# Far keys of three query tiles made by one-hot products instead of by indirect loads, in the sparse attention of a two-layer kernel

## The chip, the core and the metric

The kernel runs on one core of a Trainium2 chip. The metric is the device time of one execution in microseconds (us), from the first to the last instruction of the core. The median of the runs is the time of a version.

## What is computed

Two layers, each an attention and a feed-forward part, over 2048 tokens of 128 features. The change lies in the attention of the second layer. Cut to what matters there:

```python
# x: [2048, 128] after a layer norm; 8 heads, latent key of 32 numbers, rotated key of 32 numbers
c_kv = x @ W_dkv                                   # latent of each token, [2048, 32]
I = sum_h idx_w[h] * relu(q_i[h] @ k_i.T)          # index scores of 4 heads, [2048, 2048]
I = where(local, inf, where(causal, -inf, I))      # the 64 nearest keys are always taken
_, idx = top_k(I, 96)                              # so 64 near keys and 32 far keys per query
key_c, value = (c_kv @ W_uk)[idx], (c_kv @ W_uv)[idx]
key_r = pope((x @ W_kr)[idx], angles_k)            # pope: softplus, then a rotation
scores = (query_c @ key_c + query_r @ key_r) * scale
out = softmax(scores) @ value @ W_out
```

Each query has its own 32 far keys. A far key is a row of 64 float32 numbers: 32 of the latent and 32 that are rotated later.

## The kernel before

Tokens are cut into 16 tiles of 128 queries. `projections1` makes a table `key_table` in device memory, with one row of 64 numbers for each token, and ranks the index scores of the first three tiles. `selected_attention` does the rest. It is one program without phases. A list, `schedule`, is written slot by slot by `selected_schedule`, and every engine walks through the same list and does its own share of each entry. A slot stands for one group of 16 queries (8 groups to a tile, 128 groups in all), in a pipeline: the score of one group, the maximum of the group before it, the exponential of the one before that, and so on. Slots are numbered from 0 to 137. The maximum (`max`) of group n stands in slot n + 4, so tile t is in the maximum stage from slot 8t + 4 on.

The entries that matter here:

- `idx`, `relu`, `sum`: index scores of a later tile, on TensorE, ScalarE and VectorE (DVE).
- `rank`: rounds of top-8, index and replace on DVE, for the 32 far places of a later tile. They are spread over slots 1 to 108 by cost. The last step of a tile writes its places to `placeT` and raises `place_ready`. Six place buffers (`PLACES`) rotate.
- Pool's list is apart from the schedule. It has one indirect load for each of the 32 far ranks of a tile (16 in tile 0), 496 in all: 128 rows, one for each partition, into `far`. There are four `far` buffers (`RING`). So before the loads of tile t Pool waits until the weighted sum over tile t - 4 is done (`ctx_full`, raised by the `ctx` entries on TensorE; the second `ctx` of tile c stands in slot 8c + 16).
- `keys`: DVE rotates half a tile of far keys, in place. `keys` of tile t, first half, stands at the end of slot 8t, and second half at the end of slot 8t + 4. Before it DVE waits for the loads of that half. From slot 109 on DVE has no ranking left.
- `far`, `q`, `p`, `y`: the four things that TensorE puts into the two `turn` banks of PSUM. `far` and `p` and `q` are transposes, which ScalarE copies out; `y` is the output product, which DVE adds to `x`.
- `exp`, `norm`, `den`, `max`: the softmax on ScalarE and DVE.

What makes an engine wait is the order of its own share of the list: each engine works strictly in it.

## Time and profile before

| | |
|---|---|
| median of three runs | 2267.05 us |
| the three runs | 2263.79, 2267.05 and 2666.24 us |
| span of the profiled execution | 2263.8 us |
| time of the profiled execution itself | 2263.79 us |
| mean granted TensorE clock | 0.939 of full speed |
| `selected_attention` | from about 1579 us to the last DVE add of the attention at 2216.4 us |
| indirect loads issued by Pool | 496, of which 40 in `projections1` |

Times in a row of the profile are us from the start of the span. "Busy" counts from the start of an instruction to its modelled end, so on TensorE it includes what a matmul waits inside the pipeline. The granted clock is 1.00 at 2.4 GHz and 0.50 at 1.2 GHz. PE is TensorE, PEld its weight loads, ACT is ScalarE, POOL is GpSimd.

### The profile page before, as it was taken

What the parts mean: (1) busy time and instruction counts of PE and PEld (TensorE: products, weight loads), DVE (VectorE), ACT (ScalarE), POOL (GpSimd) and SP (SyncE); (2) the same over time, 40 slices, a digit from 0 to 9 for tenths busy, and PEclk for the clock granted to TensorE, in tenths of its full rate; (3) what the DMA queues carried; (4) which work ended last, traced back from release to release, by engine and by line L of the source; (5) the groups of instructions that cost most, each with busy time, mean ns of one, the idle gap of its engine ahead of it and who ended that gap; (6) DMA issues with size and microseconds to landing.
All of it is one profiled execution on the core that took longest, in us unless ns stands there. A gap on an engine that the chain in (4) does not pass through costs nothing. (4 is left out here: it accounts for less than half of the span.)

```text
span 2263.8 us, 56900 instructions
## 1 busy us (share of the span) xinstructions
PE 2100.6 (93%) x22674; PEld 1263.2 (56%) x22674; DVE 1789.1 (79%) x3457; ACT 1732.0 (77%) x3507; POOL 1828.5 (81%) x1239
## 2 busy tenths in 40 slices
PE   5899999999999999999999989986999899988878
PEld 1466666666666666666666646652454444444444
DVE  7788888888888888888888658978868986887214
ACT  5798898998989988988989945657566775775543
POOL 4899999999999999999999945627777777777720
PEclk9999999999999999999999989978579996999878
DMA  4000000000000000000000000111211111111101
GB/s 153 1 2 2 2 2 2 2 2 2 2 2 2 2 2 2 2 2 2 2 2 2 2 15 23 39 39 27 52 38 32 38 33 38 31 38 36 39 10 37
DMA packets 44688, 43.19 MB, mean 19 GB/s; under 512 B 21312, under 2 KB 33424, under 8 KB 44176
## 3 DMA queue, kind: packets, MB, share of 16 engines
q1 hardware_dynamic: 28560, 23.35, 3.6%
q0 software_dynamic: 15872, 16.28, 3.1%
q8 instruction: 178, 2.92, 0.5%
q14 instruction: 78, 0.64, 0.1%
HBM read 33.83 MB, written 1.57 MB: 16 GB/s over the span
## 5 line engine op out<-in xcount | busy, mean ns | idle before, releaser
L380 POOL TENSOR_TENSOR probs_lo<-probs,probs_hi 128x1024 f16<-128x1024 f32 x512 | 1076.7, 2129 | 43.0 <-ACT probs L430 42.6
L494 DVE TENSOR_REDUCE part_max<-aux 128x1 f32<-128x512 f32 x1024 | 677.9, 687 | 91.0 <-PE aux L568 86.7
L429 ACT ACTIVATE probs_hi<-scores 128x512 f16<-128x512 f32 x1024 | 630.2, 615 | 134.6 <-PE scores L601 117.3
L430 ACT ACTIVATE probs<-scores 128x512 f32<-128x512 f32 x1024 | 636.6, 622 | 0.0
L1622 POOL DMA_INDIRECT far<-key_table,placeT x456 | 451.9, 991 | 142.9 <-issue 138.7
L617 PE MATMUL acc<-v,probs_hi 128*128 128x65 f16 x4096 | 451.1, 193 | 2.3 <-POOL probs_lo L380 2.3
L619 PE MATMUL acc<-v,probs_hi 128*128 128x64 f16 x4096 | 452.3, 195 | 0.0
L621 PE MATMUL acc<-v,probs_lo 128*128 128x65 f16 x4096 | 450.6, 192 | 0.0
L617 PEld LDWEIGHTS acc<-v,probs_hi 128*128 128x128 f16 x4096 | 382.5, 96 | 82.6 <-POOL probs_lo L380 2.5
L619 PEld LDWEIGHTS acc<-v,probs_hi 128*128 128x128 f16 x4096 | 380.0, 97 | 75.5
L568 PE MATMUL aux<-k_a,q_a 128*128 128x512 f16 x1024 | 392.1, 383 | 5.2 <-DVE roped L480 2.1
L600 PE MATMUL scores<-q_a,k_a 128*128 128x512 f16 x1024 | 388.9, 380 | 6.6 <-ACT probs L430 6.5
L601 PE MATMUL scores<-q_b,k_b 65*128 65x512 f16 x1024 | 390.0, 381 | 0.0
L621 PEld LDWEIGHTS acc<-v,probs_lo 128*128 128x128 f16 x4096 | 381.6, 99 | 0.0
L601 PEld LDWEIGHTS scores<-q_b,k_b 65*128 65x128 f16 x1024 | 100.1, 98 | 112.6 <-issue 0.5
L568 PEld LDWEIGHTS aux<-k_a,q_a 128*128 128x128 f16 x1024 | 100.1, 98 | 83.1 <-DVE part_max L494 13.8
L600 PEld LDWEIGHTS scores<-q_a,k_a 128*128 128x128 f16 x1024 | 100.4, 98 | 81.5 <-ACT probs L430 26.0
L851 POOL TENSOR_TENSOR e_hid_lo<-e_hid,e_hid_hi 128x512 f16<-128x512 f32 x64 | 74.3, 1162 | 61.3 <-ACT e_hid_hi L803 61.3
L472 DVE TENSOR_TENSOR rope_term<-aux,cos 128x512 f32<-128x512 f32 x128 | 88.5, 691 | 26.4 <-PE aux L551 23.4
L1786 DVE SCALAR_TENSOR_TENSOR space<-space,idx_w 128x512 f32<-128x512 f32 (+4 forms) x111 | 72.8, 656 | 44.0 <-ACT space L1675 40.7
L1876 PE MATMUL a_score<-near_keys,qT 64*128 64x256 f32 x256 | 103.6, 489 | 0.0
L480 DVE TENSOR_TENSOR roped<-aux,rope_term 128x512 f32<-128x512 f32 x128 | 88.6, 692 | 17.6 <-DVE aux L475 1.0
(329 smaller groups left out, 3935.5 us busy)
## 6 DMA issues: line engine op xcount, KB each, us to landing
far<-key_table,placeT POOLq DMA_INDIRECT x496, 2.4
qT<-qT SPq DMA_DIRECT2D x16, 256.0 KB, 2.9
e_w<-in_e_w SPq DMA_DIRECT2D x48, 64.0 KB, 1.9
x<-in_x SPq DMA_DIRECT2D x4, 256.0 KB, 3.9
cos<-in_cos SPq DMA_DIRECT2D x1, 1024.0 KB, 6.8
sin<-in_sin SPq DMA_DIRECT2D x1, 1024.0 KB, 8.9
e_w<-in_e_w SPq DMA_DIRECT2D x2, 512.0 KB, 3.9
out<-x SPq DMA_DIRECT2D x4, 256.0 KB, 2.7
```

Of the source, the lines that this page charges most:

```text
L380: pool.tensor_tensor(probs_lo[:, slot], probs[:, wide], probs_hi[:, slot], ALU.subtract).then_inc(low_ready, 1)
L429: act.activation(probs_hi[:, slot, i], bank, ACT.Exp, scale=float(DH0) ** -0.5)
L430: act.activation(probs[:, wide, i], bank, ACT.Exp, scale=float(DH0) ** -0.5).then_inc(probs_ready, 1)
L494: dve.tensor_reduce(part_max[g % 2][:, n % QT, n // QT:n // QT + 1], bank, AX.X, ALU.max).then_inc(aux_free, 1)
L568: ins = pe.matmul(bank, qa[g % QRING][:, t * P:(t + 1) * P], ka[h % 2][:, c * CH:(c + 1) * CH], start=True, stop=True)
L600: pe.matmul(out, ka[h % 2][:, keys], qa[g % QRING][:], start=True, stop=False)
L601: pe.matmul(out, kb[h % 2][:, keys], qb[g % QRING][:], start=False, stop=True).then_inc(scores_ready, 1)
L617: pe.matmul(out, probs_hi[:, n % SLOTS, i, queries], high, start=(kt == 0 and t == 0), stop=False, skip_group_check=True)
L619: pe.matmul(out[:, 0:DH0], probs_hi[:, n % SLOTS, i, queries], low, start=False, stop=False, skip_group_check=True)
L621: ins = pe.matmul(out, probs_lo[:, n % SLOTS, i, queries], high, start=False, stop=(kt == KT0 - 1), skip_group_check=True)
L1622: pool.indirect_dma_start(far[m][:, i, :], None, keep["table"], bass.IndirectOffsetOnAxis(ap=placeT[t % PLACES][:, i:i + 1], axis=0)).then ...
L1876: pe.matmul(b[:, 0:WIN], qT[t % 2][0:KW, 0, 4 * g:4 * g + 4].rearrange("k i a h -> k (i a h)"), near[:, t * P:t * P + WIN], start=False, s ...
```

## The change

Pool no longer loads the far keys of tiles 3, 5 and 7 (`MADE`). For these, each far key is made on TensorE as a product of a one-hot matrix with the keys themselves, which lie in SBUF (`rows`).

- At the start of `selected_attention` the keys of the first 8 tiles are split into two float16 parts (`keys_split`): ScalarE writes the high part and DVE the low part. SP loads `key_id`, the number of each key.
- When a made tile is ranked, DVE copies its places as float16 in place of the transpose. SP writes them to device memory with four DMAs, waits for these, and reads them back as one row of 4096 numbers, broadcast to 128 partitions (`placeB`, 1 MB), over the first three tiles of the queries. For tile 3 it waits for the last `q` transpose of tile 2 (slot 17) before that read.
- `hot` (t, k), at the end of eight slots from slot 8t - 5 on: DVE compares 512 of these places with the key number of each partition, once for each key tile from 0 to t. That is one `tensor_scalar` of 128 x 512 in float16 for each, 4, 6 or 8 to a slot. Its results rotate through 4 tiles (tile 3) or 8 tiles (tiles 5 and 7) in `qi`, where the index queries of the first tiles were.
- `make` (t, k), one slot later: TensorE multiplies them with the high and the low part of the keys, 8 matmuls of 128 x 128 weights by 64 columns for each compared tile, into a `turn` bank, which ScalarE copies to `far`.
- `placeT` has five buffers, not six. `cap0` now lives only in `projections1`.

The other tiles go as before, and so does Pool's condition on `ctx_full`. The core of the diff:

```diff
-PLACES = 6
+PLACES = 5
+MADE = (3, 5, 7)
+MADE_AT = 1 - NG
+PER = 4
+MAKES = FAR // PER
+SPLIT = MADE[-1] + 1
...
+    made = j - 1 - MADE_AT
+    work += [("make", made // NG, made % NG)] if made // NG in MADE else []
...
+    t = (j - MADE_AT) // NG
+    work += [("hot", t, (j - MADE_AT) % NG)] if t in MADE else []
...
-    return [(t, i) for t in range(NT) for i in range(gathers(t))]
+    return [(t, i) for t in range(NT) if t not in MADE for i in range(gathers(t))]
...
+        split = sb("keys_split", [P, SPLIT, 2 * KW], F16)
+        key_id = sb("key_id", [P, SPLIT], F32)
+        placeB = QN[:, 0:3].rearrange("p t h c -> p (t h c)").bitcast(F16)[:, 0:FAR * P]
...
+        def ring_of(t):
+
+            return NIDX * (2 if t > MADE[0] else 1)
+
+        def hot_tile(t, k, kt):
+
+            e = (k * (t + 1) + kt) % ring_of(t)
+            return qi[:, e % NIDX, (e // NIDX) * CH:(e // NIDX + 1) * CH]
+
+        def wait_used(eng, t, k, kt):
+
+            if kt < t:
+                eng.wait_ge(hot_used, inner_no[t, k, kt])
+            else:
+                eng.wait_ge(turn_full, turn_no["make", t, k])
...
+                def spread_places(t):
+                    n = MADE.index(t)
+                    sp.wait_ge(place_ready, t + 1)
+                    for b in range(P // 32):
+                        sp.dma_start(dram["places"][n].rearrange("(i b r) -> b i r", i=32, b=P // 32)[b],
+                                     places16(t)[32 * b:32 * b + 32, :]).then_inc(place_out, 16)
+                    sp.wait_ge(place_out, (n + 1) * (P // 32) * 16)
+                    if n == 0:
+                        sp.wait_ge(turn_free, free_no["q", 2, 3])
+                    else:
+                        sp.wait_ge(hot_ready, hot_no[MADE[n - 1], MAKES - 1, MADE[n - 1]])
+                    sp.dma_start(placeB, dram["places"][n:n + 1].broadcast_to([P, FAR * P])).then_inc(placeB_in, 16)
+
+                sp.dma_start(key_id[:], dram["key_id"]).then_inc(key_id_in, 16)
...
+                    if t + 1 in MADE:
+                        spread_places(t + 1)
...
+                    elif kind == "make":
+                        if i == 0:
+                            if t >= RING:
+                                act.wait_ge(ctx_full, 2 * (t - RING + 1))
+                        ins = act.activation(far[t % RING][:, PER * i:PER * i + PER, :],
+                                             src[:, 0:PER * KW].rearrange("p (i k) -> p i k", i=PER), ACT.Copy)
...
+                act.activation(split[:, :, 0:KW], rows[:, 0:SPLIT, :], ACT.Copy).then_inc(high_ready, 1)
...
-                        if t >= PLACES:
-                            before = t - PLACES
+                        before = t - PLACES
+                        if before in MADE:
+                            dve.wait_ge(place_out, (MADE.index(before) + 1) * (P // 32) * 16)
+                        elif before >= 0:
                             for half in range(2):
                                 dve.wait_ge(far_in[before % RING][half], landed(before, half))
-                        dve.transpose(placeT[t % PLACES][:], place[:]).then_inc(place_ready, 1)
+                        if t in MADE:
+                            dve.tensor_copy(places16(t), place[:]).then_inc(place_ready, 1)
+                        else:
+                            dve.transpose(placeT[t % PLACES][:], place[:]).then_inc(place_ready, 1)
...
+                def hot(t, k):
+
+                    if k == 0:
+                        dve.wait_ge(placeB_in, 16 * (MADE.index(t) + 1))
+                        dve.wait_ge(idx_full, idx_no["idx", ring_of(t) - 1, len(index_chunks(ring_of(t) - 1)) * NIDX - 1])
+                    for kt in range(t + 1):
+                        o = hots.index((t, k, kt)) - hots.index((t, 0, 0))
+                        if o >= ring_of(t):
+                            wait_used(dve, *hots[hots.index((t, k, kt)) - ring_of(t)])
+                        elif k == 0 and kt == 0 and t > MADE[0]:
+                            wait_used(dve, *hots[hots.index((t, 0, 0)) - 1])
+                        dve.tensor_scalar(hot_tile(t, k, kt), placeB[:, k * CH:(k + 1) * CH], key_id[:, kt:kt + 1], None,
+                                          ALU.is_equal).then_inc(hot_ready, 1)
+
+                dve.wait_ge(high_ready, 1)
+                dve.wait_ge(key_id_in, 16)
+                dve.tensor_tensor(split[:, :, KW:], rows[:, 0:SPLIT, :], split[:, :, 0:KW], ALU.subtract
+                                  ).then_inc(split_ready, 1)
...
-                        dve.wait_ge(far_in[m][i], landed(t, i))
+                        if t in MADE:
+                            dve.wait_ge(turn_free, free_no["make", t, MAKES // 2 * (i + 1) - 1])
+                        else:
+                            dve.wait_ge(far_in[m][i], landed(t, i))
...
+                def make_keys(b, t, k):
+
+                    if k == 0:
+                        pe.wait_ge(split_ready, 1)
+                    for kt in range(t + 1):
+                        pe.wait_ge(hot_ready, hot_no[t, k, kt])
+                        for part in range(2):
+                            for i in range(PER):
+                                ins = pe.matmul(b[:, i * KW:(i + 1) * KW], hot_tile(t, k, kt)[:, i * P:(i + 1) * P],
+                                                split[:, kt, part * KW:(part + 1) * KW], start=(kt + part + i == 0),
+                                                stop=(kt == t and part == 1), skip_group_check=True)
+                        if kt < t:
+                            ins.then_inc(hot_used, 1)
+                    return ins
...
+                    if kind == "make":
+                        make_keys(b, t, i).then_inc(turn_full, 1)
+                        return
```

Three places where the order of an engine's instructions changes. First, DVE in slots 52 and 53. L1717 (L1778 after) caps the index scores of the next tile, L1816 (L1905) is `max`, L1824 (L1913) is `den`, L1786 (L1872) is `sum`, L1720 (L1781) is part of `rank`, and the four lines from L1092 are `keys`. Before:

```order
L1717 TENSOR_TENSOR space<-space,cap 128x128
L1092 TENSOR_TENSOR far_turned<-far,cos_far 128x512
L1095 TENSOR_TENSOR far_swapped<-far,sin_far 128x16x16
L1096 TENSOR_TENSOR far_swapped<-far,sin_far 128x16x16
L1098 TENSOR_TENSOR far<-far_turned,far_swapped 128x16x32
L1816 TENSOR_REDUCE biggest<-a_score 128x1
L1824 RECIPROCAL a_den<-a_den 128x1
L1786 SCALAR_TENSOR_TENSOR space<-space,idx_w 128x512
L1720 MAX a_top<-space 128x8
L1816 TENSOR_REDUCE biggest<-a_score 128x1
```

The same place on DVE after the change. L1846 is `hot`; `queries` is `placeB` and `qi` the compared tiles:

```order
L1778 TENSOR_TENSOR space<-space,cap 128x128
L1846 TENSOR_SCALAR qi<-queries,key_id 128x512 x8
L1092 TENSOR_TENSOR far_turned<-far,cos_far 128x512
L1095 TENSOR_TENSOR far_swapped<-far,sin_far 128x16x16
L1096 TENSOR_TENSOR far_swapped<-far,sin_far 128x16x16
L1098 TENSOR_TENSOR far<-far_turned,far_swapped 128x16x32
L1905 TENSOR_REDUCE biggest<-a_score 128x1
L1913 RECIPROCAL a_den<-a_den 128x1
L1872 SCALAR_TENSOR_TENSOR space<-space,idx_w 128x512
L1781 MAX a_top<-space 128x8
L1846 TENSOR_SCALAR qi<-queries,key_id 128x512 x8
L1905 TENSOR_REDUCE biggest<-a_score 128x1
```

Eight compares stand at the end of each slot, ahead of the rotation of other keys and of the next `max`.

Second, TensorE in slots 58 and 59. L1874 to L1882 (L1981 to L1989 after) are a score, L1852 (L1959) is `far`, L1848 (L1955) `q`, L1855 (L1962) `p`, L1933 and L1934 (L2040 and L2041) an `idx`. Before:

```order
L1874 MATMUL a_score<-mask,unit 128x384
L1876 MATMUL a_score<-near_keys,qT 128x256
L1882 MATMUL a_score<-farT,qT 32x128 x4
L1852 MATMUL a_turn<-ident,far 128x128 x4
L1848 MATMUL a_turn<-ident,queries 64x128 x4
L1933 MATMUL a_idx<-ki_hi,qi 128x512
L1934 MATMUL a_idx<-ki_lo,qi 128x512
L1874 MATMUL a_score<-mask,unit 128x384
L1876 MATMUL a_score<-near_keys,qT 128x256
L1882 MATMUL a_score<-farT,qT 32x128 x4
L1855 MATMUL a_turn<-ident,a_probs 128x128 x4
```

The same place on TensorE after the change, where L1925 is `make`:

```order
L1981 MATMUL a_score<-mask,unit 128x384
L1983 MATMUL a_score<-near_keys,qT 128x256
L1989 MATMUL a_score<-farT,qT 32x128 x4
L1959 MATMUL a_turn<-ident,far 128x128 x4
L1925 MATMUL a_turn<-keys_split,qi 128x64 x64
L1955 MATMUL a_turn<-ident,queries 64x128 x4
L2040 MATMUL a_idx<-ki_hi,qi 128x512
L2041 MATMUL a_idx<-ki_lo,qi 128x512
L1981 MATMUL a_score<-mask,unit 128x384
L1983 MATMUL a_score<-near_keys,qT 128x256
L1989 MATMUL a_score<-farT,qT 32x128 x4
L1925 MATMUL a_turn<-keys_split,qi 128x64 x64
```

64 small matmuls stand between the `far` transposes of a slot and its `q` or `p`.

Third, SP's queue from tile 2 on. L1606 (L1658 after) copies half of the transposed queries of a tile, L1598 (L1636) loads angles. Before:

```order
L1604 DMA mask<-in_mask 128x3072
L1606 DMA qT<-qT 64x1024 x2
L1598 DMA angle<-in_cos_q 128x64
L1598 DMA angle<-in_sin_q 128x64
L1598 DMA angle<-in_cos_near 128x64
L1598 DMA angle<-in_sin_near 128x64
```

After, with L1643 the places written out and L1650 the broadcast read of `placeB`:

```order
L1656 DMA mask<-in_mask 128x3072
L1658 DMA qT<-qT 64x1024
L1643 DMA places<-placeT 32x32 x4
L1650 DMA queries<-places 128x4096
L1658 DMA qT<-qT 64x1024
L1636 DMA angle<-in_cos_q 128x64
L1636 DMA angle<-in_sin_q 128x64
L1636 DMA angle<-in_cos_near 128x64
L1636 DMA angle<-in_sin_near 128x64
```

The query copy of tile 3 stands behind the two waits of the spread. Pool's list is the same less 96 loads: the 456 of `selected_attention` become 360.

## Rows read from the trace of the kernel before

**Rows 1.** The page's slices: tenths busy in 40 equal slices of the span.

```profile
POOL 4899999999999999999999945627777777777720
PEclk9999999999999999999999989978579996999878
```

**Rows 2.** Waits between 2083 and 2193 us: total us, times, longest.

```profile
DVE far_turned L1092 <- DMA far<-key_table,placeT: 56.5, 5, 13.3
...
POOL far L1622 <- issue: 21.0, 69, 0.3
```

**Rows 3.** Timeline of DVE, 2083 to 2172 us: start, length, operation, idle before.

```profile
2089.65 0.69 DVE L1092 TENSOR_TENSOR far_turned<-far,cos_far 128x512 f32<-128x512 f32 x1 [6.29 <-DMA far<-key_table,placeT]
...
2171.53 0.69 DVE L1092 TENSOR_TENSOR far_turned<-far,cos_far 128x512 f32<-128x512 f32 x1 [13.15 <-DMA far<-key_table,placeT]
```

**Rows 4.** Pool's loads of L1622 as a group: min/median/max ns, first and last start.

```profile
L1622 POOL DMA_INDIRECT far<-key_table,placeT x456: 938/944/1962, 1579.6 to 2169.2; - x152
...
  issue: 138.7, 455
```

**Rows 5.** Timeline of TensorE: second weighted sum of tiles 4, 5 and 6.

```profile
1810.09 1.18 PE L1899 MATMUL a_ctx<-a_probsT,far 128*32 128x32 f32 x32
...
1846.38 1.17 PE L1899 MATMUL a_ctx<-a_probsT,far 128*32 128x32 f32 x32
...
1888.32 1.92 PE L1899 MATMUL a_ctx<-a_probsT,far 128*32 128x32 f32 x32
```

**Rows 6.** Timeline of Pool, load 200 of L1622, the first of tile 8.

```profile
1838.66 0.94 POOL L1622 DMA_INDIRECT far<-key_table,placeT  x1 [0.30 <-issue]
```

**Rows 7.** Busy us of each engine in stretches, then granted clock, DMA share, GB/s.

```profile
1676.00:1714.00 38.00, 36.00 (x252) 20.12 (x248) 32.20 (x68) 23.80 (x58) 29.21 (x29) 0.82 0.16 37
1750.00:1789.00 39.00, 34.19 (x274) 18.49 (x274) 36.48 (x68) 30.34 (x69) 29.86 (x31) 1.00 0.16 38
1821.00:1863.00 42.00, 38.29 (x299) 20.28 (x297) 36.07 (x64) 32.57 (x75) 32.25 (x33) 0.98 0.16 36
2083.00:2171.50 88.50, 68.24 (x527) 38.45 (x519) 25.54 (x99) 45.20 (x105) 66.39 (x69) 0.82 0.16 37
```

**Rows 8.** Timeline of TensorE near 800 us, first attention, clock 1.00.

```profile
800.36 0.19 PE L617 MATMUL acc<-v,probs_hi 128*128 128x65 f16 x1
...
800.70 0.19 PE L621 MATMUL acc<-v,probs_lo 128*128 128x65 f16 x1
```

**Rows 9.** Groups of DVE by line and form: count, busy us, mean ns.

```profile
L98 DVE TENSOR_SCALAR e_xn<-x,mv,rstd 128x128 f32<-128x128 f32 x16 | 4.2, 341 | 0.0
...
L1349 DVE TENSOR_SCALAR softplus_u<-softplus_e 128x1024 f32<-128x1024 f32 x4 | 2.8, 688 | 1.4 <-ACT softplus_e L1258 1.4
...
L1349 DVE TENSOR_SCALAR softplus_key_u<-space 128x256 f32<-128x256 f32 x2 | 0.6, 294 | 7.6 <-ACT space L1258 7.6
```

**Rows 10.** Timeline of DVE, four one-source operations in a row.

```profile
2133.89 1.10 DVE L1765 TENSOR_SCALAR space<-x,mv,rstd 128x128 f32<-128x128 f32 x4
```

**Rows 11.** Groups of ScalarE: one kind of copy out of PSUM.

```profile
L1675 ACT ACTIVATE space<-a_idx 128x320 f32<-128x320 f32 x12 | 5.0, 433 | 0.7 <-PE a_idx L1934 0.3 <-issue 0.3
```

**Rows 12.** DMA issues of 1 MB: count, KB each, us to landing.

```profile
cos<-in_cos SPq DMA_DIRECT2D x1, 1024.0 KB, 6.8
sin<-in_sin SPq DMA_DIRECT2D x1, 1024.0 KB, 8.9
```

**Rows 13.** Timeline of ScalarE, slot 17, last query copy of tile 2.

```profile
1668.58 1.06 ACT L1636 ACTIVATE qT<-a_turn 64x512 f32<-64x512 f32 x1 [5.76 <-PE a_turn L1848]
```

**Rows 14.** Timeline of DVE, first operation of slot 20.

```profile
1678.00 0.55 DVE L1816 TENSOR_REDUCE biggest<-a_score 128x1 f32<-128x384 f32 x1
```

**Rows 15.** Timeline of Pool while DVE rotates keys (1656.95 to 1659.0 us).

```profile
1657.14 1.96 POOL L1622 DMA_INDIRECT far<-key_table,placeT  x1 [0.30 <-issue]
1659.41 0.94 POOL L1622 DMA_INDIRECT far<-key_table,placeT  x1 [0.30 <-issue]
```

More of the change, by code:

```diff
@@ L1139, in projections1 @@
             keep[n] for n in ("rows", "queries", "near_keys", "nout", "qi", "ki_hi", "ki_lo"))
-        loads = [(keep["idx_w"], "idx_w"), (keep["cap0"], "cap0"), (keep["cap"], "cap"), (cos_k, "cos_k"), (sin_k, "sin_k"),
+        loads = [(keep["idx_w"], "idx_w"), (cap0, "cap0"), (keep["cap"], "cap"), (cos_k, "cos_k"), (sin_k, "sin_k"),
                  (keep["mask"], "mask_first"), (keep["unit"], "unit"), (keep["cos_far"], "cos_far"),
@@ L1310, in first_rank @@
                     dve.wait_ge(first_summed, (NIDX - 1) * (t + 1))
-                    last, cap = (values, keep["cap0"]) if t == 0 else (values[:, index_width(t) - P:], keep["cap"])
+                    last, cap = (values, cap0) if t == 0 else (values[:, index_width(t) - P:], keep["cap"])
                     own.link(dve.tensor_tensor(last, last, cap[:], ALU.min))
@@ L1529, in gather_list @@
 def gather_list():
-    return [(t, i) for t in range(NT) for i in range(gathers(t))]
+    return [(t, i) for t in range(NT) if t not in MADE for i in range(gathers(t))]
 def landed(t, half):
-    return 256 * (t // RING + (0 if t % RING == 0 and half else 1))
+    return 256 * sum(s not in MADE and (s > 0 or half == 0) for s in range(t % RING, t + 1, RING))
 def keys_no(t, half):
@@ L1579, in selected_attention @@
         mask_in, y_added, q_copied = (sem(n) for n in ("mask_in", "y_added", "q_copied"))
+        key_id_in, high_ready, split_ready, place_out, placeB_in, hot_ready, hot_used = (sem("a1_" + n) for n in (
+            "key_id_in", "high_ready", "split_ready", "place_out", "placeB_in", "hot_ready", "hot_used"))
         sums_done = lambda n: n - (n + NIDX - 1) // NIDX
@@ L1583, in selected_attention @@
         schedule = [w for slot in range(A_SLOT + (NT + 1) * NG) for w in selected_schedule(slot, ranking)]
-        TURNS = ("q", "far", "p", "y")
+        TURNS = ("q", "far", "make", "p", "y")
         order = [w for w in schedule if w[0] in TURNS]
@@ L1590, in selected_attention, with places16 @@
         rotations = [w for w in schedule if w[0] in ("keys", "spin")]
+        hots = [(t, k, kt) for t in MADE for k in range(MAKES) for kt in range(t + 1)]
+        hot_no = {h: n + 1 for n, h in enumerate(hots)}
+        inner_no = {h: n + 1 for n, h in enumerate(h for h in hots if h[2] < h[0])}
+        def places16(t):
+            return placeT[t % PLACES][:].bitcast(F16)[:, 0:FAR]
+        def ring_of(t):
[8 more added lines that the diff above has]
+                eng.wait_ge(turn_full, turn_no["make", t, k])
         with nc.Block() as block:
@@ L1714, in rank @@
                         dve.wait_ge(summed, sums_done(idx_no["idx", t, len(index_chunks(t)) * NIDX - 1]))
-                        cols, cap = (slice(0, w), keep["cap0"]) if t == 0 else (slice(w - P, w), keep["cap"])
-                        own.mark(dve.tensor_tensor(values[:, cols], values[:, cols], cap[:], ALU.min))
+                        last = values[:, w - P:w]
+                        own.mark(dve.tensor_tensor(last, last, keep["cap"][:], ALU.min))
                     elif i % 3 == 1:
@@ L1771, in _ @@
                         normed_ahead(t)
+                    elif kind == "hot":
+                        hot(t, i)
                     elif kind == "rank":
@@ L2214, in tables @@
     t["unit"] = bfloat16(np.eye(P))
+    t["key_id"] = (P * np.arange(SPLIT)[None, :] + np.arange(P)[:, None]).astype(f32)
     t["iota"] = np.tile(np.arange(E0, dtype=f32), (P, 1))
```

3 lines of the change are left out of this document (2 added, 1 removed).

## Prediction

> **What bounds the kernel now.** I read the page's slices first, and of them only the part after 1579 us, since the change touches nothing ahead of it. There Pool stands at 7 tenths in every slice, the same for 590 us, and the granted clock moves between 5 and 9 [rows 1]. So Pool either paces the stage or runs freely beside it. The next view is the group of Pool's loads: 456 of them from 1579.6 to 2169.2 us, one every 589.6 / 455 = 1.296 us, and before each only its own issue time (138.7 us in 455 times, 0.30 each) [rows 4]. Pool waits for nobody in this stage. A tile of 32 loads takes 41.5 us.
>
> Who waits for Pool? The waits after 2083 us tell: DVE lost 56.5 us to the loads in five waits, and this view holds all waits on loads that the trace has [rows 2]. The timeline shows the first at 2083.36 to 2089.65 us, ahead of `keys` of tile 13 (second half, slot 108), and the last ends at 2171.53 us, ahead of `keys` of tile 15 (second half, slot 124) [rows 3]. So up to slot 108 Pool is not late. Only 16 slots of 138 are paced by it. The others are paced by TensorE and DVE together: in the three stretches in which the new work will lie (slots 19 to 27, 35 to 43, 51 to 59) TensorE is busy 36.0 of 38, 34.2 of 39 and 38.3 of 42 us, DVE 32.2, 36.5 and 36.1 us, ScalarE 23.8, 30.3 and 32.6 us [rows 7]. All the time that TensorE stands idle there is 10.5 us, DVE's is 14.2 us.
>
> **What is taken away: 96 loads.** That is 96 x 1.296 = 124 us of Pool's time, but Pool can't bank it. Loads of tile t wait until the sum of tile t - 4 is done. Before, this never held Pool: the sum of tile 4 ends at 1811.3 us and its load of tile 8 starts at 1838.66 us [rows 5, 6]. With three tiles gone Pool is ahead, and from tile 8 on it waits for these sums. Without any added cost, tile 8 would start at 1811.3 us, tile 9 at 1852.8, tile 10 at 1894.3 (the sums of tiles 5 and 6 end at 1847.6 and 1890.2 us, ahead of that) and the eight tiles would end 8 x 41.5 = 332 us after 1811.3, at 2143 us instead of 2170.4. So the 124 us shrink to some 27 us. Everything that is added ahead of slot 64 pushes this start back again.
>
> **What is added on TensorE.** 8 x (4 + 6 + 8) = 144 compared tiles with 8 matmuls each, 1152 in all. Twelve such matmuls in the first attention (float16, 128 x 128 weights, 64 or 65 columns) start from 800.36 to 800.70 us, 0.031 us apart at the full clock [rows 8]. That is 35.6 us at the full clock and about 71 at half. The stretches had 0.82, 1.00 and 0.98 [rows 7]; I take 36.
>
> **What is added on DVE.** 144 compares, one source and one [P, 1] scalar, 512 float16 numbers. No such form is in the trace. Two one-source float32 groups give a line: 688 ns for 1024 and 294 ns for 256 numbers [rows 9], which is 0.513 ns a number and 163 ns fixed. Two pointer scalars add 341 - (163 + 128 x 0.513) = 112 ns, so one adds 56 [rows 9]. Four in a row take 1.10 us, (1.10 - 0.341) / 3 = 0.253 us apart [rows 10], 0.09 less than one lasts. At the float32 rate a compare lasts 163 + 56 + 263 = 482 ns and costs 0.39 us; with nothing for the numbers it would cost 0.13 us. The ends are 19 and 56 us. The numbers are half as wide as in those groups, so I take half the slope, 0.257 ns a number, hence 351 ns and 0.26 us each: 37 us, 8, 12.5 and 16.5 us by tile.
>
> The Trainium skill (VectorE: DVE Perf Modes, section What auto-detection actually checks) says that a one-source operation in SBUF with 16-bit tensors of step one runs at four results a cycle, twice the float32 rate. By that rule the term is the same 37 us, by the float32 rows it is 56; no row of this trace decides it.
>
> **How the two add up.** They run side by side, and each is nearly full, so the larger counts, not the sum. The least is what is left when all idle time is filled: 36 - 10.5 = 25 us. But the idle time comes from the chain (a transposed probability, a sum, a copy, the product `y`) and not from lack of work, so I let nothing be absorbed: 37 us. ScalarE gets 24 copies of 128 x 256, below the 433 ns of one of 128 x 320 [rows 11], 10 us in all; it has over 30 us idle in the stretches [rows 7], which hides them. Without that cover they would cost their 10 us.
>
> **Small terms.** At the start DVE waits for `key_id` and for ScalarE's high part and then subtracts 512 numbers (0.69 us, as the operation in [rows 3]): I take 3 us, between 0 and 5. The 1 MB of `placeB` for tile 3 can leave only after the query copy that ends at 1669.6 us [rows 13], and DVE wants it at 1678.0 us, 8.4 us later [rows 14]. Loads of 1 MB landed in 6.8 and 8.9 us [rows 12], so up to 1 us is lost; those of tiles 5 and 7 have over ten slots. SP's next copy (queries of tile 3) stands behind that wait, but isn't due until slot 21. Five place buffers for six cost nothing: the rank of tile 9 then needs the loads of tile 4, done some 100 us before.
> The sum of what is added ahead of slot 108 is C = 37 + 3 + 1 = 41 us, bounds 25 and 75 (56 + 4, and 15 for two engines that now wait for each other slot by slot).
>
> **What comes back at the end.** Two things can be late at slot 124. The stage's own pace: the last 88.5 us (slots 108 to 124) hold 68.2 us of TensorE work at a clock of 0.82 [rows 7]. Without Pool's waits these slots take between 56 us (the same work at full clock) and 82 (with the chain's idle time); I take 68, so 20 us come back, and `keys` of tile 15 stand at 2171.5 + C - 20 = 2192.5 us. Pool: tile 10 starts when the sum of tile 6 is done, at 1890.2 + C = 1931 us, since the 96 loads of tiles 8 and 9 are over by 1925; then 6 x 41.5 = 249 us, and 1 us to land after the last, 2181 us. That is C - 31. The stage's own pace is the later one. What follows slot 124 is unchanged.
>
> The result is 41 - 20 = +21 us on the profiled time, 2263.8 + 21 = 2284.8 us. The profiled execution took its span, and the median of before lies 3.3 us above it, so 2288 us. A measurement here tells about 2% (45 us) from no change.
>
> One rule speaks against the change on Pool's side. While DVE rotates keys, a load lasted 1.96 us instead of 0.94 [rows 15], so DVE operations can hold Pool up. If each of the 64 compares of tile 7 held the loads of tiles 8 and 9 by its 0.26 us, Pool would lose 17 us there, of which 6 lie in its pause for the sum of tile 6, and its end would be 2192, beside the stage's 2192.5: nothing to the sum, but Pool would then end last as easily. The Trainium skill (SBUF — State Buffer, section Who interferes with whom) says that `tensor_scalar` in a two-port mode locks GpSimd out for its whole length, and two SBUF inputs lock only its reads; the row agrees that a lock exists.
>
> **Rivals.**
> 1. The new work is hidden. For it: DVE idles 14.2 us and TensorE 10.5 us in the stretches, and the clock there could rise from 0.82, since dense matmuls come in. Against: the busy shares. With C of 10 to 15 Pool's chain ends last (C - 31): 2263.8 - 18 + 3 = 2249 us. Chance 0.13.
> 2. Slower: the compare runs at one number a cycle, as a two-source operation of 512 numbers does (0.69 us [rows 3]). Plus the scalar, less the overlap, that is 0.66 us x 144 = 95 us; with 4 more and 14 of DVE's idle time filled, C = 85: 2267 + 65 = 2332 us. It decides from about 0.5 us for a compare on (C = 69). Chance 0.10.
> 3. Slower by lockstep: a compare needs its tile freed by the `make` of the slot before, and that `make` needs the compare. If the two loads then add instead of running side by side, C = 36 + 37 + 4 = 77: 2267 + 57 = 2324 us. Chance 0.08.
> 4. Pool paces the whole stage after all, and its 124 us come out: 2143 us. The sole five waits speak against it. Chance 0.02.
>
> **How the numbers follow.** The forecast, C from 16 to 69, has 0.67. Faster by over 2% is rival 4 alone, since with C = 0 the gain ends at 31 us: 0.02. Slower by over 2% is rivals 2 and 3: 0.18. The rest, 0.80, is within 2%. The range reaches from C = 20 with Pool last (2256) to halfway into the slow rivals (2330).
>
> **What would show it.** DVE's group of 144 compares: 0.35 us each if right, 0.48 or 0.75 if not. Waits of DVE on loads: near zero at the end, and Pool now idle for TensorE's sums ahead of tiles 8 to 10. `keys` of tile 13 about 41 us later than 2083 us. The three stretches longer by 8, 12 and 17 us. Wrong it would be above all if slots 108 to 124 ran at half clock (82 us or more), or if the clock of the slices that show 5 and 7 [rows 1] rose to 9.

## The result and the profile after

The changed kernel took 2287.82 us (median of 4 runs, 2285.18 to 2290.1), the kernel before 2265.86 in runs beside it (2263.79 to 2666.24): 22 us more, a ratio of 1.0097 with a 95% interval of 1.0082 to 1.0112. One run of before, the one of 2666.24 us, was disturbed; the other three took 2263.79 to 2267.05. The profiled execution took 2285.18 us with a span of 2283.4, 19.6 more than the 2263.8 of before. I forecast 2288.

The groups of what was added. DVE's compares and split, TensorE's products, ScalarE's copies (columns: count, busy us, mean ns, idle before and who ended it):

```profile
L1846 DVE TENSOR_SCALAR qi<-queries,key_id 128x512 f16<-128x512 f16 x144 | 42.4, 362 | 0.0
L1851 DVE TENSOR_TENSOR keys_split<-rows,keys_split 128x512 f16<-128x512 f32 x1 | 0.7, 693 | 3.3 <-DMA key_id<-in_key_id 3.3
L1925 PE MATMUL a_turn<-keys_split,qi 128*128 128x64 f16 x1152 | 43.3, 201 | 16.6 <-DVE qi L1846 16.6
L1700 ACT ACTIVATE far<-a_turn 128x256 f32<-128x256 f32 x24 | 9.2, 384 | 49.8 <-PE a_turn L1925 49.8
```

A compare lasts 362 ns (forecast 351), the group is busy 42.4 us (forecast 37), and DVE never waits ahead of one. TensorE waits 16.6 us for them. Against [rows 4] and [rows 2], Pool's group and the page's waits:

```profile
L1676 POOL DMA_INDIRECT far<-key_table,placeT x360: 938/944/1892, 1578.3 to 2176.9; - x180
POOL far L1676 <- PE a_ctx L2006: 135.9, 5, 45.2
```

96 loads fewer, and still the last load starts at 2176.9 us where it was 2169.2. The 124 us went into five waits for the weighted sums. Three of them, in Pool's timeline, are ahead of tiles 8, 9 and 10:

```profile
1830.89 0.94 POOL L1676 DMA_INDIRECT far<-key_table,placeT  x1 [45.22 <-PE a_ctx L2006]
...
1882.04 0.94 POOL L1676 DMA_INDIRECT far<-key_table,placeT  x1 [10.35 <-PE a_ctx L2006]
...
1928.67 0.94 POOL L1676 DMA_INDIRECT far<-key_table,placeT  x1 [6.41 <-PE a_ctx L2006]
```

DVE no longer waits for a load anywhere, so the 56.5 us of [rows 2] are gone. The same two `keys` as in [rows 3], in DVE's timeline, have no wait behind their numbers:

```profile
2117.03 0.65 DVE L1092 TENSOR_TENSOR far_turned<-far,cos_far 128x512 f32<-128x512 f32 x1
...
2183.57 0.67 DVE L1092 TENSOR_TENSOR far_turned<-far,cos_far 128x512 f32<-128x512 f32 x1
```

Where the 19.6 us came from is read best slot by slot. Slot s starts where DVE's `max` of group s - 4 starts (L1816 before, L1905 after). From the two timelines, in us:

| slot | before | after | shift |
|---|---|---|---|
| 16 | 1654.8 | 1654.0 | -0.8 |
| 20 | 1678.0 | 1674.7 | -3.3 |
| 28 | 1715.5 | 1719.2 | +3.7 |
| 36 | 1756.3 | 1760.1 | +3.8 |
| 44 | 1788.5 | 1807.3 | +18.8 |
| 52 | 1826.8 | 1846.2 | +19.4 |
| 64 | 1876.7 | 1918.8 | +42.1 |
| 72 | 1929.6 | 1961.0 | +31.4 |
| 76 to 108 | 1945.5 to 2082.6 | 1979.5 to 2116.4 | +33.8 |
| 124 | 2157.8 | 2183.0 | +25.3 |
| 128 | 2178.5 | 2199.5 | +21.0 |

The three made tiles cost 7, 15 and 22.7 us where they stand (slots 20 to 28, 36 to 44, 52 to 64). But then eight slots with no made work in them take 10.7 us less than before. The windows show why. Slots 64 to 68 and 68 to 72, before and then after (columns as in [rows 7]; the number ahead of the last two is the granted clock):

```profile
1876.66:1906.11 29.45, 28.07 (x140) 14.32 (x140) 16.22 (x26) 14.01 (x31) 22.44 (x24) 0.56 0.11 26
1906.11:1929.61 23.50, 21.70 (x151) 11.26 (x152) 18.38 (x31) 16.34 (x37) 18.02 (x19) 0.89 0.20 43
```

```profile
1918.76:1942.84 24.08, 21.60 (x163) 11.95 (x161) 16.10 (x28) 16.18 (x37) 13.65 (x15) 0.96 0.10 21
1942.84:1960.96 18.12, 16.32 (x120) 7.86 (x120) 17.88 (x32) 13.81 (x31) 14.16 (x14) 0.93 0.23 48
```

The same work, and DVE as busy as before (16.2 and 16.1 us in slots 64 to 68), but TensorE ran at 0.56 before and at 0.96 now. That is the digit 5 in the page's slices of before [rows 1]. (Four of the runs below have no made work at tile 7 either: e1, e4, e5 and e15. They took 45.6 to 49.2 us for these eight slots, where it was 52.9 before and 42.2 after. So 3 to 7 of the 10.7 us remain against them; the rest is that the profile of before had the deepest fall of all.) The slices after have no 5:

```profile
POOL 4899999999999999999999936637453256777710
PEclk9999999999999999999999989977699999999788
```

The tail, slots 108 to 128, took 95.9 us before and 83.1 now, which gives 12.8 back.

### The profile page after: what moved, and what is told of

Read it like the earlier page. It is cut to its first block and busy times, and to the rows that moved or that the text cites. A ratio compares the mean times of both kernels' runs of the same rounds, so it can differ in the third digit from the quotient of the medians.

```text
span 2283.4 us, 59326 instructions
## 1 busy us (share of the span) xinstructions
PE 2121.5 (93%) x23826; PEld 1290.6 (57%) x23826; DVE 1831.1 (80%) x3602; ACT 1740.7 (76%) x3532; POOL 1733.0 (76%) x1143
## 5 line engine op out<-in xcount | busy, mean ns | idle before, releaser
L380 POOL TENSOR_TENSOR probs_lo<-probs,probs_hi 128x1024 f16<-128x1024 f32 x512 | 1076.2, 2125 | 43.0 <-ACT probs L430 42.4
L1676 POOL DMA_INDIRECT far<-key_table,placeT x360 | 355.8, 988 | 248.9 <-PE a_ctx L2006 135.9
L1872 DVE SCALAR_TENSOR_TENSOR space<-space,idx_w 128x512 f32<-128x512 f32 (+4 forms) x111 | 72.7, 655 | 34.4 <-ACT space L1736 30.6
L475 DVE TENSOR_TENSOR aux<-aux,sin 128x512 f32<-128x512 f32 x128 | 89.5, 699 | 13.2 <-PE aux L551 0.2
```

The lines of the kernel that those rows point to most:

```text
L380: pool.tensor_tensor(probs_lo[:, slot], probs[:, wide], probs_hi[:, slot], ALU.subtract).then_inc(low_ready, 1)
L475: dve.tensor_tensor(bank, bank, keep["sin"][:, cols], ALU.mult).then_inc(rope_turned, 1)
L1676: pool.indirect_dma_start(far[m][:, i, :], None, keep["table"], bass.IndirectOffsetOnAxis(ap=placeT[t % PLACES][:, i:i + 1], axis=0)).then ...
```

## The experiments

Times are medians; each group of kernels has runs of the kernel before beside it (2264.22, 2265.89, 2265.67 and 2265.33 us). To tell the clock apart from the work I use one more figure throughout: the **clock's loss**, the sum over the four-slot stretches from slot 16 to 76 of length x (1 - granted clock). It is the time at most that these slots would save at the full clock: 39 us before, 20 us after. It belongs to one profiled execution, not to the kernel: e13_ring12 differs from the changed kernel only from slot 51 on, yet its profile stood 10.7 us later at slot 52, and its loss is 41 us against 20.

| kernel | compares | products | us | ratio to before, 95% | clock's loss |
|---|---|---|---|---|---|
| e1_removal | 0 | 0 | 2239.74 | 0.9872 to 0.9905 | 43 |
| e2_compares | 144 | 0 | 2275.48 | 1.0038 to 1.0080 | 46 |
| e3_products | 0 | 1152 | 2268.93 | 1.0001 to 1.0023 | 22 |
| e10_uncoupled | 144 | 1152 | 2272.02 | 1.0024 to 1.0045 | 15 |
| after | 144 | 1152 | 2287.82 | 1.0082 to 1.0112 | 20 |
| e7_high | 144 | 576 | 2293.09 | 1.0105 to 1.0138 | 51 |
| e12_low7 | 144 | 832 | 2290.23 | 1.0083 to 1.0126 | 36 |
| e13_ring12 | 144 | 1152 | 2288.84 | 1.0051 to 1.0150 | 41 |
| e4_made3 | 32 | 256 | 2260.98 | 0.9973 to 1.0022 | 36 |
| e5_made35 | 80 | 640 | 2262.25 | 0.9975 to 1.0001 | 41 |
| e11_made7 | 64 | 512 | 2263.97 | 0.9972 to 1.0009 | 26 |
| e14_made7_ring12 | 64 | 512 | 2260.53 | 0.9973 to 1.0014 | 23 |
| e15_fill | 0 | 160 useless | 2264.66 | 0.9985 to 1.0006 | 43 |

**Removal alone.** The loads of tiles 3, 5 and 7 go, and nothing makes their keys.

```diff
-    work += [("make", made // NG, made % NG)] if made // NG in MADE else []
-    work += [("hot", t, (j - MADE_AT) % NG)] if t in MADE else []
```

> The 96 loads of tiles 3, 5 and 7 are left out, and nothing stands in their place: no compares, no products, no copies to far, no split, no broadcast. The far keys of these tiles are whatever the buffer holds (Pool clears the one of tile 3), so that part of the computation is left out. Theory (only the last slots were paced by Pool, and Pool then waits for the weighted sums): 20 to 31 us less than before, 2235 to 2246 us, most likely 2245; Pool idles for TensorE's sums ahead of tiles 4, 6 and 8 and DVE waits for no load. Rival A (Pool paces the whole stage): 124 us less, 2142 us. Rival B (the end is held by a TensorE at half clock anyway): nothing, 2260 to 2266 us.

24.5 us less than before, as the theory said. So of 124 us of Pool's work a fifth comes out. Its waits say where the rest is:

```profile
POOL far L1674 <- PE a_ctx L2000: 106.6, 4, 46.3
```

**One engine's share at a time.** In e2 the `make` entries are left out, in e3 the `hot` entries and the spread of the places (the products then read whatever lies in `qi`); both keep the removal and the split.

> The run without the 96 loads, plus DVE's part alone: split, spread of the places and the 144 compares, without the 1152 products and the 24 copies (the far keys of the three tiles are left out again). Theory (TensorE and DVE are each nearly full and the two parts run side by side): 25 to 43 us above the run without loads, near what the whole change costs above it. Rival (the two parts add): about half of it, 15 to 22 us. Granted clock in slots 60 to 68 tells whether the products raised it: by that idea it falls to about 0.6 here as before the change.

> The run without the 96 loads, plus TensorE's and ScalarE's part alone: split, 1152 products on the index queries as they lie there, and 24 copies to far, without compares and without the spread (so the far keys of tiles 3, 5 and 7 are wrong ones, the rest is computed). Theory (side by side): 25 to 40 us above the run without loads. Rival (the two parts add): 15 to 25 us, so that both parts together give what the whole change does. Granted clock in slots 60 to 68 near 0.95 if the products hold it up.

Over the removal the compares alone cost 35.7 us and the products 29.2, together 64.9, the larger one 35.7. Each lies in the range of the side-by-side theory. The change costs 48.1: neither "the larger counts" nor "they add". The clock did not split as expected: in slots 60 to 64 and 64 to 68 it was 0.72 and 0.79 in e2 (expected 0.6), 0.94 and 0.79 in e3 (expected 0.95). The groups of e2 and e3 show the work alone, 364 ns for a compare and a product without a wait:

```profile
L1845 DVE TENSOR_SCALAR qi<-queries,key_id 128x512 f16<-128x512 f16 x144 | 42.6, 364 | 0.0
```

```profile
L1917 PE MATMUL a_turn<-keys_split,qi 128*128 128x64 f16 x1152 | 39.8, 197 | 0.0
```

**Both, but without the waits between them.**

```diff
-            if kt < t:
-                eng.wait_ge(hot_used, inner_no[t, k, kt])
-            else:
-                eng.wait_ge(turn_full, turn_no["make", t, k])
+            eng.wait_ge(hot_ready, hot_no[t, k, kt])
...
-                        pe.wait_ge(hot_ready, hot_no[t, k, kt])
...
-                                ins = pe.matmul(b[:, i * KW:(i + 1) * KW], hot_tile(t, k, kt)[:, i * P:(i + 1) * P],
+                                ins = pe.matmul(b[:, i * KW:(i + 1) * KW], qi[:, kt % NIDX, 3 * CH + i * P:3 * CH + (i + 1) * P],
```

> All 144 compares and all 1152 products are done, but neither waits for the other: the products read tiles of the index queries in place of the one-hot tiles (so the far keys of tiles 3, 5 and 7 are wrong), and a compare does not wait for the product that read its ring tile before. Theory A (the two engines' times add because each waits for the other at every ring tile): without these waits the larger of the two sets the time, the removal's 2240 plus 36, so 2274 to 2278. Theory B (they add since the rest of the pass already needs both engines in turn, whatever the waits at the ring are): 2284 to 2288, as the changed kernel.

All the work and 2272, 16 us less than the change. Theory A holds, and by more than it asked: this kernel is even 3.5 us under the compares alone. (Its profiled run, 2266.72 us, was the fastest of eight.) Slots 52 to 64, after and in e10:

```profile
1846.18:1918.76 72.58, 63.37 (x823) 41.06 (x822) 60.82 (x136) 40.97 (x97) 47.65 (x49) 0.90 0.15 33
```

```profile
1842.48:1903.55 61.07, 56.88 (x807) 36.40 (x805) 60.27 (x137) 40.40 (x96) 45.80 (x46) 1.00 0.18 38
```

Without the waits DVE is full (60.3 of 61.1 us) and TensorE has the full clock. With them TensorE ran at 0.90, and 7.3 of the 11.5 us between the two rows are at most what that clock takes (72.58 x 0.10). So part of the price of the lockstep is paid through the clock.

**Which of the two waits it is.** The ring of one-hot tiles for tile 7 grows from 8 to 12:

```diff
-            return NIDX * (2 if t > MADE[0] else 1)
+            return NIDX * {3: 1, 5: 2, 7: 3}[t]
```

> The changed kernel with all its work, but the one-hot tiles of tile 7 go round a ring of 12 in place of 8, so a compare of VectorE may run four tiles further ahead of the products. Theory A (of the 16 us that the waits between the two engines cost, the half that lies at tile 7 is the wait of a compare for the ring tile): 5 to 8 us less, 2280 to 2283. Theory B (the wait that costs is the other one, TensorE's for compares that stand behind a scan in VectorE's queue, which a longer ring does not bring forward): 2286 to 2290.

> As with tile 7 alone made (2264), with the ring of 12. Theory A of the run before: 2256 to 2259, faster than before by a few us; theory B: 2262 to 2266.

The medians do not decide this: the four runs with the ring of 12 lie at 2280.34, 2281.45, 2296.23 and 2302.33 us, on both sides of the changed kernel's 2287.82, and with tile 7 alone made 2260.53 for 2263.97 is a difference that the ranges (2253 to 2275, 2256 to 2279) don't bear out. The traces decide it. Slots 52 to 64 with the ring of 12, against the 72.58 us of the changed kernel:

```profile
1856.94:1929.71 72.77, 63.49 (x823) 41.13 (x822) 60.83 (x136) 40.98 (x97) 47.82 (x49) 0.90 0.15 33
```

The longer ring changes nothing there, nor with tile 7 alone made (these slots take 21.9 us more than before with the ring of 8 and 21.8 with that of 12), and it can't, since in the changed kernel DVE is idle for 0.0 us ahead of its compares. A compare that waits for its ring tile is not what costs. What is left is TensorE's wait for compares that stand behind other work in DVE's queue: 16.6 us in seven waits. The longest, in TensorE's timeline and then what DVE did meanwhile:

```profile
1784.75 2.72 PE L1925 MATMUL a_turn<-keys_split,qi 128*128 128x64 f16 x48 [3.99 <-DVE qi L1846]
```

```profile
1780.09 0.67 DVE L1092 TENSOR_TENSOR far_turned<-queries,angle 128x512 f32<-128x512 f32 x1
...
1783.64 0.69 DVE L1098 TENSOR_TENSOR queries<-far_turned,far_swapped 128x512 f32<-128x512 f32 x1
1784.26 1.79 DVE L1846 TENSOR_SCALAR qi<-queries,key_id 128x512 f16<-128x512 f16 x6
```

Three of the seven, 9.8 us, stand behind such a rotation of queries; the other four, 6.8 us, behind a step of the ranking with a `FIND_INDEX8`, the scan of theory B. So most of the wait is for the rotations, not for the scan. No run puts the compares in another place, so what that would give back is not shown.

**Fewer products.** `for part in range(2)` becomes `range(1)`: high halves alone.

> Only the high halves of the keys are taken by the products: 576 of 1152 are left out, so the far keys of tiles 3, 5 and 7 lack their low part. All 144 compares, the 24 copies and all waits between them stay. Theory (compares and products lie side by side and VectorE's 42 us with its waits set the pace): 0 to 6 us less than the changed kernel, 2282 to 2288. Rival (the products' time adds to the compares', as the 84% of the sum at slot 64 says): half of the 29 us that the products cost alone goes, less what the clock takes back: 10 to 15 us less, 2272 to 2278.

Both fall: half of TensorE's added work is gone, and the time is 5 us longer, not shorter, outside what either allowed. The clock's loss is 51 us against 20, but not all of that is the products' doing: in slots 16 to 20, ahead of the first product, the clock was 0.58 here and 1.00 in the changed kernel's profile, and this profile stood 5.0 us later at slot 20. So I gave back 256 of the 576 products, at tile 7 (`range(2 if t == 7 else 1)`):

> Low halves are multiplied for tile 7 alone: 320 of the 1152 products are left out (the far keys of tiles 3 and 5 lack their low part), and TensorE does 256 products more than with high halves alone (2293). Theory (those 256 products keep the granted clock up in the 50 us in which tile 7 is made and behind: 0.93 to 0.96 rather than 0.70 to 0.76 in slots 60 to 68, and what the clock gives back is more than the 8 us they take): no slower than with high halves alone, 2280 to 2290. Rival (the clock of that run fell for another reason, and TensorE's work costs time where it is done): 2297 to 2301.

2290.23, no slower than without them. The two profiles are the same to 0.5 us up to slot 56. Slots 52 to 60, 60 to 64, 64 to 68 and 68 to 72, with high halves alone:

```profile
1852.94:1905.98 53.04, 43.69 (x469) 25.82 (x467) 47.70 (x112) 27.93 (x65) 34.81 (x36) 0.89 0.15 30
1905.98:1925.84 19.86, 18.08 (x120) 9.23 (x120) 13.11 (x25) 13.32 (x33) 15.29 (x16) 0.76 0.19 39
1925.84:1951.69 25.85, 24.05 (x140) 12.60 (x140) 16.22 (x26) 14.03 (x31) 13.33 (x14) 0.70 0.09 19
1951.69:1974.90 23.21, 21.41 (x145) 10.83 (x145) 18.44 (x32) 16.32 (x37) 17.72 (x19) 0.87 0.20 44
```

and with tile 7's low halves too:

```profile
1852.93:1906.24 53.31, 45.83 (x701) 31.88 (x699) 47.87 (x112) 26.97 (x62) 34.25 (x36) 0.94 0.15 31
1906.24:1923.60 17.36, 15.20 (x122) 8.10 (x122) 12.87 (x25) 13.94 (x36) 13.14 (x14) 0.95 0.19 43
1923.60:1947.66 24.06, 21.59 (x164) 12.11 (x162) 16.10 (x28) 16.17 (x37) 13.65 (x15) 0.96 0.11 21
1947.66:1965.78 18.12, 16.32 (x143) 8.48 (x143) 17.88 (x32) 13.79 (x31) 14.16 (x14) 1.00 0.23 48
```

Where tile 7 is made, 232 more products in the rows cost 0.3 us, since DVE's 47.8 us set the pace there. In the 12 slots behind, 59.5 us instead of 68.9, only the clock differs. The other profiles agree but for one: slots 64 to 68 had 0.94 to 1.00 in the six kernels with compares and all of tile 7's products (the changed one, e10 to e14) and 0.56 to 0.80 in the seven with half of these products or none, but e3, all products and no compares, had 0.79. The pair is one profile of each; in the medians the gain is 2.9 us and the intervals overlap, so its size is less sure than its sign in these rows.

**Useless products before.** The kernel before, with 32 products of constants ahead of five turns.

```diff
+FILLED = (("q", 8, 0), ("far", 7, 1), ("q", 8, 1), ("q", 8, 2), ("far", 7, 2))
...
+                    if (kind, t, i) in FILLED:
+                        for _ in range(32):
+                            pe.matmul(b[:, 0:KW], ki_hi[:, 0:P], ki_hi[:, 0:KW], start=True, stop=True)
```

> The kernel before, with no keys made at all, and 160 products of no use (of constants, 128x128 weights by 64 columns, into a turn's bank before it is filled) put into five turns of the slots 58 to 63, ahead of the stretch of 29.4 us in which the granted clock was 0.56; nothing is left out. They cost some 5 us at full clock where TensorE does not wait. Theory (TensorE's own work just ahead decides whether the clock falls there, whatever the work is): 0.9 or more in the slots 64 to 68, which then take 22 to 24 us, 10.7 us given back behind, so 4 to 8 us less than before, 2258 to 2262. Rival (the clock fell for something else that the made work changes, or the fall only moves): no stretch comes out faster, and the time is 2266 to 2271.

2264.66: no gain, and not the theory's 2258 to 2262. In the profile the clock does rise, to 0.80 and 1.00 from the 0.56 and 0.89 shown above. Slots 60 to 64, 64 to 68 and 68 to 72:

```profile
1873.67:1890.86 17.19, 15.76 (x199) 9.24 (x198) 12.85 (x26) 12.27 (x31) 13.23 (x14) 0.93 0.21 41
1890.86:1918.37 27.51, 25.43 (x165) 13.78 (x165) 16.11 (x26) 16.10 (x37) 20.80 (x23) 0.80 0.16 27
1918.37:1936.50 18.13, 16.33 (x143) 8.46 (x143) 17.89 (x31) 13.84 (x31) 14.16 (x14) 1.00 0.25 49
```

These 12 slots take 62.8 us where before they took 66.9 (13.90 + 29.45 + 23.50). But the products themselves lengthened the first row by 3.3 us, and the two profiles already differed by 10.9 us at slot 56, ahead of all of them, through other stretches of low clock. Nor is it shown that the products raised the clock. The run with tile 3 alone made (below) has nothing new in these slots, and its rows are the same but for those 3.5 us:

```profile
1874.18:1887.89 13.71, 11.93 (x96) 5.98 (x96) 12.68 (x26) 10.86 (x28) 10.66 (x11) 0.91 0.23 45
1887.89:1915.41 27.52, 25.46 (x165) 13.78 (x165) 16.11 (x27) 16.09 (x37) 20.82 (x23) 0.80 0.13 26
1915.41:1933.54 18.13, 16.33 (x143) 8.49 (x143) 17.89 (x32) 13.83 (x31) 14.17 (x14) 1.00 0.23 48
```

And the time could hardly tell: in this kernel DVE still waits for loads at the end (44.9 us), and Pool's last load starts at 2168.1 us (2169.2 before). The 7.8 us by which this profile is late at slot 108 are gone by slot 128, and by the same reckoning a gain ahead of slot 108 would have been swallowed too. So the question that this run asked stays open.

**Fewer made tiles.** `MADE = (3,)`, `(3, 5)` and `(7,)` in place of `(3, 5, 7)`.

> Only tile 3 is made, which takes 4 compared tiles to a slot where tiles 5 and 7 take 6 and 8; Pool loads the others. Theory: C is 3 + 1 + 8 = 12 us, the end gives 20 back and Pool ends 19 us earlier, so 8 us less than before: 2258 us. Rival (what comes back at the end is tied to the 96 loads taken away, a third of it for 32): 12 - 7 = 5 us more, 2271 us.

> The far keys of tiles 3 and 5 are made, those of tile 7 are loaded again: 80 compares, 640 products, 16 copies, and 64 loads taken from Pool. Theory (the price sits where the made tile stands, and tile 7's is the largest): in the run with three made tiles, the beginning of slot 52 to that of slot 64 cost 22.7 us, of which the granted clock in the slots after gave back 10.7; without tile 7, 18 to 20 of the 22 us that the change costs go: 2260 to 2268, the same as before. Rival (the price is a fixed one of the ring, the split and the spreading, or lies with Pool's remaining loads): 2275 to 2282.

> Only tile 7's far keys are made (64 compares, 512 products, 8 copies, 32 loads taken from Pool); those of tiles 3 and 5 are loaded. Theory (Pool's saving counts only in so far as it isn't lost in the hold by the four buffers of far keys; loads saved at tile 7 come after the holds of tiles 4 and 5): the made work adds 22 us at slot 64, the clock gives back some of it, and Pool's 44 us of loads less, of which some 27 are left after the hold at tile 8, take the waits of the tail away: 2264 to 2271. Rival (what the tail gives back follows the number of loads left out, whichever tile they are of, a third of 20 us): 2274 to 2282.

All three are no slower than before (0.9998, 0.9988 and 0.9990), and only the three tiles together cost 22 us. Shifts against before at slot 108, and what slots 108 to 128 give back, from the timelines. Each row is one profiled execution; e1's and e5's were the slowest of six and ten, 11.9 and 10.4 us above their medians.

| made | shift at 108 | back by 128 | left |
|---|---|---|---|
| none, loads left out (e1) | +3.9 | 15.6 | -11.7 |
| none, all loads (e15) | +7.8 | 8.6 | -0.8 |
| 3 | +4.8 | 11.3 | -6.5 |
| 3, 5 | +24.7 | 15.6 | +9.1 |
| 7 | +14.6 | 12.7 | +1.9 |
| 3, 5, 7 | +33.8 | 12.8 | +21.0 |
| 3, 5, 7, ring of 12 (e13) | +44.7 | 12.7 | +32.0 |

The front grows with every tile, though one profile can't say by how much: the two rows with three tiles are 10.9 us apart. The tail does not grow: one tile less for Pool gives back nearly as much as three, and no tile less (e15) still 8.6 us. Two ends compete for slot 128, and the later one counts. Where DVE still waits for loads, slot 128 starts 8 to 10 us after Pool's last load does, however late slot 108 was: 2169.2 and 2178.5 us before, 2168.1 and 2177.6 in e15, 2164.0 and 2172.0 with tile 3 made. In the eleven other profiles, which wait for loads there 7.2 us at most, it starts 73.5 to 83.1 us after slot 108: 83.1 with tile 7, with all three and in e13, 80.3 with tiles 3 and 5, 80.2 in e1. By an estimate from these figures, slot 108 of the kernel before could come some 13 us later (2178.5 - 2082.6 - 83.1; with the shortest of those tails, 73.5, it would be 22) before its time grows at all, with no load taken from Pool. One made tile stays near that; three go 21 us past it. With tile 3 alone made, DVE still waits for loads after 2083 us, 39.1 us where it was 56.5 [rows 2]:

```profile
DVE far_turned L1092 <- DMA far<-key_table,placeT: 39.1, 4, 11.7
```

Of the expectations, that of tiles 3 and 5 holds (2262.25 in 2260 to 2268) and that of tile 7 just does (2263.97 for 2264 to 2271); tile 3 alone came out between theory and rival (3 us less than before, not 8 less or 5 more).

## Why the prediction came true

The total was right to 1 us, and that is in part luck: its terms were not all right, and two errors cancel. The sizes below come from one profile of each kernel.

**DVE's term: right.** A compare was forecast at 351 ns and measured at 362. All of them were forecast at 37 us; they were busy 42.4 us, 0.29 us each and not 0.26, and cost 35.7 alone. Of the two prices weighed, the Trainium skill's (VectorE: DVE Perf Modes, What auto-detection actually checks) is the one that the trace bears out: the float32 rows would have made 482 ns. Rival 2 is out by that row.

**"They run side by side, and each is nearly full, so the larger counts": half wrong.** Slots 20 to 64 grew by 45.4 us, not 37: by 7.0, 15.0 and 22.7 in the three made stretches, forecast 8, 12 and 17. The larger alone would be 35.7, as e2 shows, and e10 shows that without the waits between the engines the whole would have been 32.3 over the removal. The lockstep of rival 3 exists and costs 16 us; it priced 36.

**The clock: missing.** I wrote that a rise of the digits 5 and 7 would prove me wrong, and gave it no price. It rose, and gave back 10.7 us at slots 64 to 72 and 2.5 at slots 16 to 20 (0.59 before, 1.00 after), and took 2.5 at 72 to 76 (0.89, then 0.79). The 2.5 at slots 16 to 20 can't be put down to the change: there the 14 profiles have either 0.58 to 0.59 (eight) or 1.00 (six), and e13, with the same code there as the changed kernel, has 0.58. The 3 + 1 us of small terms did not show: DVE waited 3.3 us for `key_id`, but slot 16 started 0.8 us earlier than before. So C came to -0.8 - 2.5 + 45.4 - 10.7 + 2.5, with roundings the 33.8 of the table, instead of 41.

**The tail: "so 20 us come back, what follows slot 124 is unchanged": failed.** The last `keys` moved as forecast, and even more: 2171.53 to 2183.57 us is +12.0, which is C - 21.8. But the slots behind it took 15.9 us up to the start of slot 128, and 7.0 before (2178.47 - 2171.53). The last wait of 13.15 us in [rows 3] was DVE's alone; in it TensorE was busy for 10.7 us and ScalarE for 5.3, and DVE then found its next inputs nearly ready. The stage's own pace was forecast well: 68 us for slots 108 to 124, measured 66.6. But what came back is not the price of the 56.5 us of waits. It is the room that the kernel before had at its end, some 13 us by the estimate above. At +33.8 us the stage's own pace decides the end, and the 96 loads no longer matter: before, Pool began tile 10 at 1921.81 us without a wait, and with the sum of tile 6 as late as it is now it would have begun at 1928.67 with all its loads too, and ended as it did (an estimate from these rows; no run adds the work and keeps the loads). To take the later of two ends was right; the term that failed is what comes back by slot 128, put at 20 us and measured at 12.8.

The two misses, 7.2 us too much in C and 7.2 us too much given back, cancel in the sum at slot 128, and 1.4 us more came back behind it (21.0 to 19.6). That they match to the tenth is chance: the profile of e13, the same kernel up to slot 51, has 44.7 us in place of the 33.8.

**Pool: right.** Tile 10 was forecast at 1931 us and started at 1928.67; tiles 8 and 9, by the same terms worked out slot by slot at 1835 and 1883 us, started at 1830.89 and 1882.04. (The prediction's "96 loads of tiles 8 and 9" are 64; its times use 64.) What I overlooked are the early holds: Pool waits for the sums of tiles 0 and 2 too, 29.50 and 44.41 us ahead of tiles 4 and 6. That changes nothing with all three tiles made, but it is why one tile alone frees little of Pool: with tile 3 made its last load starts 5.2 us earlier (2164.0 for 2169.2), with tile 7 made 10.2 (2159.0). The 36 loads beside the compares of slots 52 to 60 had a median of 945 ns, the longest 1244, against the 944 of [rows 4], and one of them (1847.44 to 1848.38) lies wholly beside eight compares back to back (1846.91 to 1849.28) and took 0.94 us like the rest. So the compares did not hold Pool up; the lock that the Trainium skill (SBUF — State Buffer, Who interferes with whom) gives `tensor_scalar` does not show in this trace.

## What to carry to other kernels

A wait at the end of a pipeline is room for the stages ahead of it. Before a load is taken off the late engine, work out both ends, its own and that of the others without it: up to their distance (here some 13 us, an estimate) added work is free, and once the other engines end later than the late one, no further relief of it counts. A gain in front of such a wait does not show in the time either, so a test of it needs a kernel that does not wait there. Where two full engines hand tiles to each other in order, price between the larger and the sum, and take the waits away in one experiment to learn the price of the lockstep. Look at which wait stands in the trace, too: here it was the consumer's alone, and a longer ring did nothing. And before work is taken off TensorE, look at the granted clock of the stretches behind: here less work on it was slower. Compare profiles from the slot on at which their code differs, since up to there they can already be 11 us apart.

## What the hardware showed that I had not expected

- 576 products fewer made the kernel 5 us slower (2290.33 to 2295.86 us for 2285.18 to 2290.10), and in one profile of each, 256 back at one tile made 12 slots behind it 9.4 us faster, at a granted clock of 0.95 to 1.00 instead of 0.70 to 0.87.
- In the same schedule with the same work, the granted clock of a four-slot stretch fell in one kernel's profile and not in another's: slots 28 to 32 took 19.4 us at 1.00 before and 25.2 us at 0.73 in e15, which changes nothing ahead of slot 58. Runs of one kernel differ by 20 us and more (e14: 2253.24 to 2274.73; e4: 2256.60 to 2284.10), so a single profile can't carry a difference of 10 us unless it is read from the slot at which two kernels part.
